# A two-pass expert block on one core: prologue reordered, weights staged at once, loads gated by the list's own half sequence

### What is the reference?

```python
def ffn(x):                      # 8 experts, hidden 512, top 2
    logits = x @ router_w.T + router_b
    topk_val, topk_idx = top_k(logits, 2)
    weights = softmax(topk_val)
    # expert e: h = x @ w1[e].T + b1[e]; h1, h2 = split(h); (silu(h1) * h2) @ w2[e].T + b2[e]
    return sum over the two chosen experts of weights * expert(x)

def lru(x):                      # complex diagonal recurrence along the sequence
    xs = associative_scan(Lambda, B_norm @ x)
    return (C @ xs).real + D * x

x = x + 0.5 * ffn(layernorm(x))
x = x + lru(layernorm(x))
x = x + 0.5 * ffn(layernorm(x))
```

### What was edited?

The staging area holds six w1 (two more lie in the output buffers, free until the tiles run), and w2 goes into the buffers of the later read-back, so that every weight load is issued without a wait. The prologue on VectorE is put in another order: sequences 1 and 2 are chosen together, sequence 3's slots come ahead of the tiles, and the low parts of w2 are made last; the first tile's down products wait for them. The second copy of a row is a DMA of SyncE. The bias of w2 is one product with a picking matrix in place of two. Each entry of the tile list carries the number of its half sequence; GpSimd counts the halves that have landed (`s_rows`), and a load waits for its own. The core of the diff:

```diff
-STAGED = 4
+STAGED = 6
+AT_HALF = 1 << 19
+ALL_SENT = (TOPK * GT * (BATCH - 2) - AHEAD_2 - 1) // 2
+LATE_SENT = max(BURSTS)
+        def w1st(e):
+            if e < STAGED:
+                return wst[:, e, :]
+            flat = yout[:, :, :, :].rearrange("p i r d -> p (i r d)")
+            return flat[:, (e - STAGED) * 2 * HID:(e - STAGED + 1) * 2 * HID]
...
# SyncE
             for e in range(NE):
-                if e == STAGED:
-                    for dst, src in small:
-                        sp.dma_start(dst, src).then_inc(s_small, 16)
-                if e >= STAGED:
-                    sp.wait_ge(s_wl, 2 * (e - STAGED + 1))
-                sp.dma_start(wst[:, e % STAGED, 0:2 * HID], w1_t[:, e, :]).then_inc(s_w[e % STAGED], 16)
-                sp.dma_start(wst[:, e % STAGED, 2 * HID:], w2_t[:, e, :]).then_inc(s_w[e % STAGED], 16)
+                load_w1(e)
+            for dst, src in small:
+                sp.dma_start(dst, src).then_inc(s_small, 16)
+            for i in range(NE // 2):
+                sp.dma_start(w2st[:, i * 2 * HB * P:(i + 1) * 2 * HB * P].rearrange("p (e w) -> p e w", e=2),
+                             w2_t[:, 2 * i:2 * i + 2, :]).then_inc(s_w2, 16)
+            def second_row(f, g):
+                sp.wait_ge(s_low, f * BATCH + g + 1)
+                for half in range(2):
+                    ts = slice(half * GT // 2, (half + 1) * GT // 2)
+                    sp.dma_start(rows16[:, 1, g, ts, :], rows16[:, 0, g, ts, :]).then_inc(s_row[g][half], 16)
             for f in range(2):
+                for g in range(BATCH if f == 0 else LATE):
+                    second_row(f, g)
...
-                    for h in range(HALVES):
-                        if t == FIRST_OF[h]:
-                            sp.wait_ge(s_sent[h], 16 * SENDS * (f + 1))
+                    halves = sp.value_load(half_i[0:1, f, t:t + 1], min_val=1, max_val=HALVES)
+                    sp.wait_ge(s_rows[f], halves)
...
# GpSimd
+            def rows_landed(f, h):
+                pool.wait_ge(s_sent[h], 16 * SENDS * (f + 1))
+                pool.sem_inc(s_rows[f], 1)
             def send_row(f, g, i):
+                if i % SENDS == 2 and (g, i) != (0, 2):
+                    rows_landed(f, 2 * g + i // SENDS - 1)
...
# ScalarE
-            def second_row(f, g):
-                act_e.wait_ge(s_low, f * BATCH + g + 1)
-                for half in range(2):
-                    ts = slice(half * GT // 2, (half + 1) * GT // 2)
-                    nc.scalar.copy(rows16[:, 1, g, ts, :], rows16[:, 0, g, ts, :]).then_inc(s_row, 1)
-            for g in range(BATCH):
-                if g + 1 < BATCH:
-                    normalise(number["ffn", 0, g + 1])
-                    high_part(0, g + 1)
-                    if g > 0:
-                        weight_high(g - 1)
-                    transposed(number["ffn", 0, g + 1])
...
+            for g in range(1, BATCH):
+                normalise(number["ffn", 0, g])
+                if g < LATE:
+                    high_part(0, g)
+                transposed(number["ffn", 0, g])
+                if g == 1:
+                    exp_dif(0, 0)
+                if g < LATE:
+                    weight_high(2 * g - 2)
+                    weight_high(2 * g - 1)
+            high_part(0, LATE)
+            weight_high(4)
+            weight_high(5)
+            exp_dif(0, 1)
+            exp_dif(0, 2)
...
+            for e in range(6, NE):
                 weight_high(e)
+            exp_dif(0, LATE)
+            for i in range(NE // 2):
+                second_high(i)
...
# VectorE
+            together(row_weights(0, 0), slots(0, 0), scales(3, 1))
             row_parts(0, 1)
-            together(choose(0, 1), scales(3, 1))
-            weights_and_slots(0, 1)
             weight_low(0)
+            weight_low(1)
             row_parts(0, 2)
-            together(choose(0, 2))
-            weight_low(1)
-            dve.wait_ge(s_small, 16 * 10)
+            dve.wait_ge(s_small, 16 * 11)
...
-            weights_and_slots(0, 2)
+            together(choose(0, 1), choose(0, 2))
+            weight_low(2)
+            weight_low(3)
+            together(row_weights(0, 1), slots(0, 1), choose(0, 3))
+            together(tile_table(0, BATCH), row_weights(0, 2), slots(0, 2))
             row_parts(0, 3)
-            together(choose(0, 3))
-            together(tile_table(0, BATCH))
-            weight_low(2)
             together(tile_list(0, 0))
...
-            for e in range(3, NE):
-                weight_low(e)
+            weight_low(4)
+            weight_low(5)
+            weight_low(6)
+            weight_low(7)
+            together(row_weights(0, LATE), slots(0, LATE))
+            second_bias()
+            for i in range(NE // 2):
+                second_low(i)
...
# TensorE
+            logits(0, 0)
+            transpose_rows(1)
+            rank(0, 0)
+            logits(0, 1)
+            transpose_rows(2)
+            logits(0, 2)
+            transpose_rows(3)
+            rank(0, 1)
+            bias_rows()
+            logits(0, 3)
+            rank(0, 2)
+            rank(0, 3)
...
             def down(e_reg, t, c, n):
                 if c == 0:
+                    if t == 0:
+                        pe.wait_ge(s_w2l, NE // 2)
+                        pe.wait_ge(s_b2, 1)
```

More of the change, by code:

```diff
@@ L48 @@
 SENDS = TOPK * GT // 2
-NOWHERE = NE * NE * REG + NE - 1
+NLOW = 32
+AT_HALF = 1 << 19
+NOWHERE = HALVES * AT_HALF + NE * NE * REG + NE - 1
+ALL_SENT = (TOPK * GT * (BATCH - 2) - AHEAD_2 - 1) // 2
+LATE_SENT = max(BURSTS)
 HALF = SEQ // 2
@@ L98, in macaron_block @@
         bias = sb("bias", [P, 2 * HB, NTILE])
-        b2p = sb("b2p", [P, NE * P], FP16)
+        b2q = sb("b2q", [P, P], FP16)
+        of_pair = sb("of_pair", [P, NE])
+        pick_e = sb("pick_e", [P, NE, P], FP16)
         rwt = sb("rwt", [P, NE])
@@ L105, in macaron_block @@
         dest_i = sb("dest_i", [P, TOPK, BATCH, GT], I32)
[L106 to L112, removed]
+        lg = sb("lg", [P, 2, GT, NE])
+        m1 = sb("m1", [P, 2, GT])
+        m2 = sb("m2", [P, 2, GT])
+        rr = sb("rr", [P, 2, GT])
+        oh1 = sb("oh1", [P, 2, GT, NE])
+        oh2 = sb("oh2", [P, 2, GT, NE])
+        tmp8 = sb("tmp8", [P, 2, GT, NE])
         oh = sb("oh", [P, 2, GT, NE], FP16)
         seen = sb("seen", [P, 2, HALVES + 1, NE], FP16)
-        seen1 = sb("seen1", [P, 2, NE])
+        seen1 = sb("seen1", [P, 2, 2, NE])
         dif = sb("dif", [P, 2, GT])
@@ L190, in yin_of @@
             return xn[:, :, :, :] if g == 2 else xnt[:, 0:2, :].rearrange("p k (t d) -> p k t d", t=GT)
-        b2b = yin[0:2, 0, :, :, :].rearrange("p k t d -> p k (t d)")
-        b2h = yin[0:2, 1, :, :, :].rearrange("p k t d -> p k (t d)").bitcast(FP16)
+        w2st = yin[:, :, :, :, :].rearrange("p i k t d -> p (i k t d)")
+        def w1st(e):
[3 more added lines that the diff above has]
+            return flat[:, (e - STAGED) * 2 * HID:(e - STAGED + 1) * 2 * HID]
         rot = [gate_flat[:, i * NC:(i + 1) * NC] for i in range(4)]
         yre, yim = [act_flat[:, i * NC:(i + 1) * NC] for i in range(2)]
+        picks = pick_e[:, :, :].rearrange("p e d -> p (e d)")
         yin_flat = yin[:, :, :, :, :].rearrange("p i k t d -> p (i k t d)")
+        of_half = bt_pow[:, 0, 0, 0:SEGS].rearrange("p (h e) -> p h e", h=HALVES)
+        b2s = bt_pow[:, 1, 0, :]
+        b2m = bt_pow[:, 1, 1, :].bitcast(FP16)[:, 0:P]
+        lacks = bt_pow[:, 1, 2:4, :].rearrange("p k d -> p (k d)")[:, 0:LATE * (HALVES - 1) * NE]\
+            .rearrange("p (g h e) -> p g h e", g=LATE, h=HALVES - 1)
+        spare = bt_pow[:, 0, :, :].rearrange("p k d -> p (k d)")[:, 2 * HB * NTILE:]
+        entry, of_expert = spare[:, 0:NTILE], spare[0:SEGS, NTILE:2 * NTILE]
+        chosen = bt_pow[0:SEGS, 0, :, :].rearrange("p k d -> p (k d)")[:, 0:2 * HB * NTILE]\
+            .rearrange("p (j t) -> p j t", j=2 * HB)
         scaled = [yin_flat[:, i * P:(i + 1) * P] for i in range(2 * (2 * CHUNK - 1))]
@@ L210, in macaron_block @@
         s_small = sem("s_small")
-        s_w = [sem(f"s_w{i}") for i in range(STAGED)]
+        s_w1 = [sem(f"s_w1_{e}") for e in range(NE)]
+        s_w2 = sem("s_w2")
+        s_pick = sem("s_pick")
+        s_picked = sem("s_picked")
         s_route = sem("s_route")
@@ L215, in macaron_block @@
         s_ones = sem("s_ones")
-        s_wh = sem("s_wh")
-        s_wl = sem("s_wl")
+        s_w1h = sem("s_w1h")
+        s_w1l = sem("s_w1l")
+        s_w2h = sem("s_w2h")
+        s_w2l = sem("s_w2l")
         s_b1u = sem("s_b1u")
@@ L237, in macaron_block @@
         s_sent = [sem(f"s_sent{h}") for h in range(HALVES)]
+        s_rows = [sem(f"s_rows{f}") for f in range(2)]
         s_cnt = sem("s_cnt")
@@ L259, in macaron_block @@
         s_x1 = sem("s_x1")
-        s_row = sem("s_row")
+        s_row = [[sem(f"s_row{g}_{h}") for h in range(2)] for g in range(BATCH)]
         s_bpow = sem("s_bpow")
```

(114 more changed lines are left out.)

50 lines of the change are left out of this document (24 added, 26 removed).

### What did one profiled run look like?

How to read it: one execution, slowest core, us unless ns; L and a number is a source line. 1 busy time by engine, 2 the same in 40 slices (tenths; PEclk the granted TensorE clock), 3 DMA queues, 4 the chain that set the end, 5 groups by cost and what they waited for, 6 DMA issues and landing times.

```text
span 518.4 us, 15532 instructions
## 1 busy us (share of the span) xinstructions
PE 437.7 (84%) x4664; PEld 390.6 (75%) x4664; DVE 433.0 (84%) x1393; ACT 362.6 (70%) x808; POOL 300.9 (58%) x307
## 2 busy tenths in 40 slices
PE   7663149999999999999897985799999999999930
PEld 3553039999999999985786975498889999999930
DVE  8888969889999998768999897689987777777771
ACT  3899158888888888875417653588778888888830
POOL 1177877777777655542000677767677776444460
PEclk9555569999999999999999999699999999999975
DMA  7433645534333322217000111643345554232266
GB/s 263 167 109 114 166 90 126 125 90 93 83 82 84 80 53 59 54 43 289 12 0 1 38 57 48 106 82 74 84 115 112 92 87 79 52 57 66 40 238 243
DMA packets 83328, 49.92 MB, mean 96 GB/s; under 512 B 70670, under 2 KB 73488, under 8 KB 83252
## 3 DMA queue, kind: packets, MB, share of 16 engines
q1 hardware_dynamic: 74164, 31.99, 26.1%
q0 software_dynamic: 9088, 16.94, 11.4%
HBM read 17.25 MB, written 23.24 MB: 78 GB/s over the span
## 4 chain that ended last, share of the span: by engine, by line
PE 59%; DVE 23%; ACT 6%; DMA 5%; issue 4%; SPq 0%; POOL 0%; DVEq 0%; ACTq 0%; POOLq 0%
PE bank L1416 12%; PE bank L1418 12%; PE bank L1417 12%; PE bank L1436 6%; PE bank L1437 6%; PE bank L1438 6%; DVE wst L1179 2%; DVE bn L768 2%; DVE xres L1063 2%; ACT xn L533 2%; PE bank L1387 2%; DMA y<-yout,meta 2%; PE bank L1430 1%; PE bank L1368 1%; DVE rows L804 1%
## 5 line engine op out<-in xcount | busy, mean ns | idle before, releaser
L488 POOL DMA_INDIRECT y<-yout,meta x156 | 162.4, 1041 | 96.4 <-ACT yout L641 54.5
L471 POOL DMA_INDIRECT rows<-rows,slot_i x128 | 136.5, 1066 | 107.8 <-DVE slot_i L864 69.2
L1179 DVE SCALAR_TENSOR_TENSOR wst<-bank,bias,wst 128x256 f32<-128x256 f32 x312 | 149.6, 481 | 47.6 <-ACT wst L623 46.2
L1416 PE MATMUL bank<-xt_t,w1h 128*128 128x256 f16 x624 | 172.0, 276 | 19.4 <-ACT bias L619 12.4
L623 ACT ACTIVATE wst<-bank,bias 128x256 f32<-128x256 f32 x312 | 146.9, 474 | 47.4 <-PE bank L1418 39.0
L1418 PE MATMUL bank<-xt_t,w1l 128*128 128x256 f16 x624 | 171.9, 275 | 0.0
L1417 PE MATMUL bank<-xt_t,w1h 128*128 128x256 f16 x624 | 171.9, 275 | 0.0
L1436 PE MATMUL bank<-w2h,wst 128*128 x624 | 120.6, 219 | 0.3
L1438 PE MATMUL bank<-w2h,wst 128*128 x624 | 120.1, 219 | 0.0
L1437 PE MATMUL bank<-w2l,wst 128*128 x624 | 120.0, 219 | 0.0
L1185 DVE TENSOR_TENSOR wst<-wst 128x512 f16<-128x512 f32 x156 | 107.7, 690 | 3.2 <-ACT wst L631 2.4
(11 more groups left out here) (230 smaller groups left out, 506.4 us busy)
## 6 DMA issues: line engine op xcount, KB each, us to landing
wst<-in_w_t SPq DMA_DIRECT2D x8, 512.0 KB, 5.2
yin<-y SPq DMA_DIRECT2D x8, 512.0 KB, 5.3
y<-yout,meta POOLq DMA_INDIRECT x156, 2.8
rows<-padrow SPq DMA_DIRECT2D x18, 130.0 KB
xres<-in_x SPq DMA_DIRECT2D x8, 256.0 KB, 4.6
wst<-in_w_t SPq DMA_DIRECT2D x8, 256.0 KB, 6.0
rows<-rows,slot_i POOLq DMA_INDIRECT x128, 2.5
wst<-y SPq DMA_DIRECT2D x4, 512.0 KB, 5.8
```

The lines of the kernel that those rows point to most:

```text
L471: pool.indirect_dma_start(out=rows_dram[f], out_offset=bass.IndirectOffsetOnAxis(ap=slot_i[:, k, f, g, t:t + 1], axis=0), in_=rows[:, k, g ...
L488: pool.indirect_dma_start(out=y_dram[f], out_offset=bass.IndirectOffsetOnAxis(ap=meta_i[:, t % METAS, r, 0:1], axis=0), in_=yout[:, t % OU ...
L1179: V.scalar_tensor_tensor(act[:, j, :], up_bank(f, t, j)[:, SLOT:], bias[:, HB + j, t:t + 1], gate[:, j, :], ALU.add, ALU.mult).then_inc(s_ ...
L1416: T.matmul(o, w1h[:, bass.ds(at, P)], xt_t[:, t % STEP, 0, :], start=True, stop=False)
```

### How fast was the old version?

| what | us |
|---|---|
| time, median of 3 runs | 520.62 (520.55 to 521.87) |
| the profiled execution | 520.11, span 518.4 |
| TensorE matmul busy | 437.7 (84%) |
| VectorE busy | 433.0 (84%) |
| ScalarE busy | 362.6 (70%) |
| GpSimd busy | 300.9 (58%) |
| 0 to 69 us: TensorE busy, granted clock | 32.91, 0.61 |
| 69 to 90 us: the same | 18.37, 0.91 |
| 90 to 228 us: the same | 138.00, 1.00 |
| 228 to 337 us: the same | 90.20, 0.95 |

### What happened to the run time?

New time over old: 0.985, so faster.

The changed kernel takes 513.91 us (511.23 to 515.16, 4 runs) against 521.25 us in the runs beside it: a ratio of 0.985 with a 95% interval of 0.9826 to 0.9874, 7.3 us faster by the medians.

What follows compares the result with a forecast made beforehand. The vector engine was taken to bound the prologue, and the start of the matrix engine's stream to set the time. Sum: 520.6 - 9 (first pass) - 1.5 (middle) = 510 us, range 504.5 to 515.5.

Steps and rivals of the forecast that it cites:

- The first pass, predicted at 9 us: First pass of expert tiles: an earlier start of the matrix engine's stream and no slot wait save 9 us.
- first activation forecast at 65 us: Prologue: the vector engine reaches the first activation at 65 us against 71.87, 7 us earlier.
- release the first tile near 57.5 us: Prologue: after table and list near 52.5 us, four low parts at 1.21 us each let the matrix engine start.
- fill its six banks and stall 3 us: First tiles: the vector engine is busy until about 65 us, so the matrix engine fills its banks and stalls.
- The middle, predicted at 1.5 us: Middle stage: the scalar engine loses the second rows' copy; about 1.5 us of 4.1 us in three waits comes back.
- The second pass, predicted untouched: Second pass: its stall near 370 us stays, as the loader there waits for the ends of sequence 3.
- exact halves: Loads' waits for landed half sequences: claimed not to touch the second pass's stall near 370 us.
- The feared scatter: Sequence 1's slots some 10 us later and queued second rows delay the scatter; tiles wait: about 524 us, slower 0.05.

### Why was the prediction right in sum and wrong about the second pass?

The prediction was 510 us (504.5 to 515.5), faster; the kernel took 513.91 us against 521.25. The direction and the range held; the gain was 7.3 us instead of 10.5. With the one unpriced step taken out, the reading of the half sequence, the kernel took 510.69 us.

**The main cause.** The first tiles start at 57.63 us instead of 69.35, the first products of w2 at 66.54 instead of 79.56, and the first pass ends at 221.11 us instead of 230.83, 9.7 us earlier. About half of that is a chain that is gone: low part of one expert's weights, load of the expert four places on, high part, low part. With four staging slots and the low parts of experts 2 and 3 made late again, the last load started at 53.98 us, the first tile began at 66.88 us, the first pass ended at 225.56 us and the kernel took 518.23 us. The other 5.3 us stay even with that chain: its first tile is still 2.5 us earlier than before, and TensorE's wait of 2.2 us for sequence 3's slots, between the first tile's products, is gone, because these slots are made ahead of the tiles. The chain needs late low parts: with four slots alone, in the new order, the first tile began at 57.42 us (515.61 us). So it is not that all weights are staged at once; in the new order four slots are enough. Whether enough slots with late low parts would do as well was not run.

**The first pass, predicted at 9 us, measured 9.7.** The order of VectorE's work was added up well: first activation forecast at 65 us and seen at 63.71. Two details were wrong. The low parts of w1 were to release the first tile near 57.5 us; they were made by 56.6 us, and TensorE waited until 57.63 us for the tile's rows, which SyncE loaded at 53.87 us. And TensorE was to fill its six banks and stall 3 us. It didn't, because it ran at the lower of its two levels (granted clock 0.50 between 55 and 60 us, after a wait of 4.69 us, 1.00 from 65 us) and had work until VectorE came. With four staging slots alone the full clock came 2.5 us sooner, and there it did stall, 1.0 us. The Trainium skill, "TensorE: Matmul & The Clock Gate", Part 1, says that the lower clock is the default and that activity releases the full one. The trace agrees, with the 0.50 after the wait and the 1.00 later. That 9 and 9.7 agree is partly luck: at the first products of w2 the pass was 13.0 us ahead, and 3.3 us of it were lost again on the way, which the prediction did not count.

**The middle, predicted at 1.5 us, measured at -0.7.** The copy of the second rows did stand in the path, and its size was right: in two turns (one sequence of the recurrence each) the time from the ranks to the recurrence's products fell from 2.95 to 2.10 us, 1.7 us in all. With the copy put back on ScalarE the wait of these products in one turn rose from 0.78 to 1.64 us, and the stage took 100.47 us instead of 99.28. The step that failed here is the clock: the prediction left it as it was before. In the eight microseconds with the first router products of this stage the granted clock was 1.00 before and 0.57 after. From these products to the ranks it took 280.55 - 274.07 = 6.48 us before and 273.21 - 264.44 = 8.77 us after, 2.3 us lost on the same work (the window, then the timeline of TensorE, first before, then after):

```profile
274.00:282.00 8.00, 7.39 (x67) 6.84 (x65) 7.45 (x26) 6.23 (x13) 0.00 (x0) 1.00 0.01 2
```

```profile
274.07 1.92 PE L1277 MATMUL bank<-rwt,xnt 128*128 128x8 f32 x16
...
280.55 0.20 PE L1296 MATMUL bank<-oh,before 128*128 128x64 f16 x1 [0.48 <-DVE oh L827]
```

```profile
264.00:272.00 8.00, 8.00 (x42) 7.89 (x43) 7.42 (x26) 5.12 (x12) 0.00 (x0) 0.57 0.23 68
```

```profile
264.44 3.04 PE L1345 MATMUL bank<-rwt,xnt 128*128 128x8 f32 x16
...
273.21 0.19 PE L1364 MATMUL bank<-oh,before 128*128 128x64 f16 x1
```

The run with the copy back on ScalarE had 0.57 there too, so the copy isn't what lowered it. Every one of the seven traces with the new prologue drops below 1.00 somewhere in the 88 us after its first pass (lowest 8 us window 0.75 to 0.83), at places that differ; the kernel before stays at 1.00 there, but it has one trace. What starts the drop isn't shown.

**The second pass, predicted untouched, measured 4.2 us longer.** This is the step that failed. The prediction looked at what the exact halves might save, found that the loader near 370 us waits for something else, and gave the reading of the half sequence no price. SyncE reads it into a register for every tile. A load that also carries a padding block went from 3.97 to 4.76 us of SyncE, above the 4.07 us that TensorE takes for a tile, and one without padding from 2.56 to 3.21 us. Over the whole span SyncE had waited 64.7 us (58.3 and 6.4) for TensorE to free a buffer. After the change it waited 11.3 us, with the half sequence as a constant 40.5. With the half sequence as a constant, and the same waits, a padded load took 3.85 us, the second pass 177.89 instead of 181.62 us, and the kernel 510.69 us. With the half sequence read twice the kernel took 524.33 us, more than before the change, and SyncE never waited for TensorE to free a buffer. With the padding's row as a constant instead, a padded load took 3.88 us and the second pass 178.13 us. With the copies of that pass's second rows taken from SyncE again it still took 181.49 us. So the loss is SyncE's work on registers for each tile, not a wait for rows and not the copies. The Trainium skill, "Perfetto Trace Analysis", Optimizing DMA Performance, lists the issuing engine's sequencer among the things a kernel can be bound by. The trace agrees in part, with SyncE in the chain for whole tiles of 4.40 us. But the page describes that case as solid DMA slices, and here DMA issues fill 2.02 of the 4.40 us; and it names large descriptors as what matters, where here one register load made the difference.

**The feared scatter.** The way to a slower kernel that the prediction named, slots of sequence 1 that come too late for the scatter, did not happen. Those slots came at 41.5 us instead of 32.0, but GpSimd was still sending the rows of sequence 0 until 46.7 us. One load did wait for landed rows, 5.2 us, until 148 us (2.1 us before), but TensorE had products throughout that stretch.

**Where the rest of an earlier start goes.** The kernel with the old chain started 9.3 us later than the change but ended its first pass only 4.5 us later. After the change SyncE's loads stand in the chain from 50 to 109 us, and once they are made cheaper, with the half sequence as a constant, GpSimd is behind them: it waits 0.4 us for outputs between 60 and 225 us, its scatters follow each other 1.3 to 1.8 us apart, and the first pass still ends at 222.05 us. By these rows GpSimd would take most of a still earlier start; no run shows it.

### What carries over to other kernels?

Give the engine that issues the loads a budget for each tile, like a compute engine, and compare it with the tile's compute time in the stretch where it has the most to do: a value read into a register is cheap once and dear when it lifts 3.97 us above 4.07. When a start is moved forward, ask which engine's total work then becomes the limit of the pass. And before crediting deeper staging, look at when a slot becomes free: with its last user made earlier, four slots here gave the same start as all weights staged (57.42 and 57.63 us).

### What did the runs show of the hardware that was not expected?

- Reading one more table value and waiting on it costs SyncE 0.65 us for a load without padding (2.56 to 3.21) and 0.79 us with padding (3.97 to 4.76). The read itself is 0.27 us and its register step 0.16 us in the median tile. The padded figures are means of seven loads, in which some issues took 1.8 to 2.1 us instead of 1.2, before and after.
- The price of falling behind depends on how fast one catches up. A second read of the half sequence for each tile added 0.34 us to a padded load but 10.4 us to the kernel; loads without padding then took 3.69 us against TensorE's 4.07, and SyncE did not catch up in either pass.
- GpSimd's indirect scatters follow each other at 1.3 us from start to start, often at 1.8 us. Before the change it waited 19.5 us for outputs between 60 and 225 us, and 0.4 us with the half sequence as a constant: a busy share of 61% of the span in that kernel hid an engine that limited one stage.
